# Feed-forward layer moved into the scan's segments, with the copies, softplus sums and norm steps rearranged

### What does this kernel compute?

```python
def _L1_attn_ref(...):                       # x: 2 x 2048 x 256, D_INNER 512, D_STATE 16
    xz = x @ W_in
    x_b, z = jnp.split(xz, 2, axis=-1)
    xc = _silu(causal_conv4(x_b) + conv_b)
    proj = xc @ W_xproj                      # 16 + 16 + 16 columns
    delta = jax.nn.softplus(delta_raw @ W_dt + b_dt)
    A_bar = jnp.exp(delta[..., None] * A)
    Bx = delta[..., None] * B_in[:, :, None, :] * xc[..., None]
    h = a_t * h + bx_t                       # the scan over the tokens
    y_t = jnp.einsum('bds,bs->bd', h, c_t) + D_param * xc_t
    return (y * _silu(z)) @ W_out

def _L1_ffn_ref(x, W1, b1, W2, b2):          # 256 -> 1024 -> 256
    def _quantize(W):
        gamma = jnp.mean(jnp.abs(W))
        return jnp.clip(jnp.round(W / (gamma + EPS)), -1.0, 1.0)
    h = jax.nn.relu(jnp.einsum('bsd,fd->bsf', x, _quantize(W1)) + b1)
    return jnp.einsum('bsf,df->bsd', h, _quantize(W2)) + b2

x = _layernorm(x + _L1_attn_ref(x, ...))
x = _layernorm(x + _L1_ffn_ref(x, ...))
```

### What was edited?

The feed-forward layer has no phase of its own any more. Its steps for a segment are placed among the units of the next two segments of the scan: "turn" (transpose of the normed rows) and "turned" (its copy), "h" (8 up products, now f32, of 512 columns), "relu" (on ScalarE), "y" (8 down products, f32), "F", "LN2", "root2", "last" (sum, second norm, written to the output). The last segments' steps follow the scan. The weights are loaded during the combine phase, and summed and rounded by VectorE ahead of the first scan, in f32. The three-way bf16 split and the intermediate x3_rows are gone.

The drive is written straight into the ring h in which the scan then works in place, the decay ring in PSUM has 2 buffers and not 4, y_ps has one bank and not two, and b_sb one copy and not two. ScalarE's steps stand some units later than the TensorE products that they read. Of the softplus, VectorE's three steps over 128 x 2048 go to GpSimd, as 12 steps of 128 x 512 for a segment, and ScalarE has one step more of 128 x 2048 ("back") and two steps for each T product (Abs and Relu). The norm's Newton step is three scalar_tensor_tensor forms and not four operations.

```diff
@@ layernorm_scale @@
-    dve.tensor_tensor(nr, var, rough, ALU.mult).then_inc(b["newton"], 1)
-    dve.wait_ge(b["newton"], n * 4 + 2)
-    dve.tensor_tensor(nr2, nr, rough, ALU.mult).then_inc(b["newton"], 1)
-    dve.wait_ge(b["newton"], n * 4 + 3)
-    dve.tensor_scalar(nr, nr2, -0.5, 1.5, ALU.mult, ALU.add).then_inc(b["newton"], 1)
-    dve.wait_ge(b["newton"], n * 4 + 4)
-    dve.tensor_tensor(rstd, rough, nr, ALU.mult).then_inc(b["rstd_done"], 1)
+    dve.wait_ge(b["newton"], n * 3 + 1)
+    dve.scalar_tensor_tensor(nr, var, -0.5, rough, ALU.mult, ALU.mult).then_inc(b["newton"], 1)
+    dve.wait_ge(b["newton"], n * 3 + 2)
+    dve.scalar_tensor_tensor(nr2, nr, 1.0, rough, ALU.mult, ALU.mult).then_inc(b["newton"], 1)
+    dve.wait_ge(b["newton"], n * 3 + 3)
+    dve.scalar_tensor_tensor(rstd, nr2, 1.5, rough, ALU.add, ALU.mult).then_inc(b["rstd_done"], 1)
...
@@ constants and the table of steps @@
-DRING = 4
+DRING = 2
...
 SSM_STEPS = {
-    "PE": [(3, "O", 0), (7, "O", 1), (11, "X", 0), (11, "direct", 0), (13, "X", 1), (15, "X", 2), (17, "X", 3), (21, "Z", 0),
-           (23, "Z", 1), (23, "P", 0), (25, "T", 0), (27, "T", 1), (27, "direct", 1), (29, "T", 2), (31, "T", 3),
-           (35, "Z", 2), (37, "Z", 3), (43, "direct", 2), (59, "direct", 3)],
-    "ACT": [(13, "X", 0), (15, "X", 1), (17, "X", 2), (19, "X", 3), (22, "silu", 0), (23, "Z", 0),
-            (25, "Z", 1), (26, "P", 0), (28, "T", 0), (30, "T", 1), (32, "T", 2), (34, "T", 3),
-            (36, "abs", 0), (36, "exp", 0), (37, "Z", 2), (38, "one", 0), (39, "Z", 3), (40, "ln", 0), (42, "silu", 1),
-            (46, "apply", 0)],
-    "DVE": [(2, "skip", 3), (5, "O", 0), (9, "O", 1), (14, "conv", 0), (16, "conv", 1), (18, "skip", 0), (18, "conv", 2),
-            (20, "conv", 3), (26, "P", 0), (29, "LN", 0), (33, "LN", 1), (34, "skip", 1), (42, "soft", 0), (43, "soft", 1),
-            (44, "soft", 2), (50, "skip", 2)],
-    "Pool": [(36, "root", 0), (50, "u", 0), (50, "u", 1), (50, "u", 2), (50, "u", 3)],
+    "PE": [(0, "y", 2), (1, "X", 0), (2, "h", 4), (4, "X", 1), (4, "y", 3), (4, "X", 2), (5, "direct", 0), (7, "X", 3),
+           (7, "h", 5), (9, "O", 0), (13, "O", 1), (15, "y", 4), (16, "P", 0), (16, "h", 6), (16, "y", 5), (17, "T", 0),
+           (17, "h", 7), (20, "T", 1), (21, "T", 2), (21, "T", 3), (25, "y", 6), (25, "y", 7), (30, "direct", 1), (30, "Z", 0),
+           (33, "Z", 1), (38, "direct", 2), (38, "Z", 2), (40, "turn", 0), (41, "Z", 3), (44, "h", 0), (48, "y", 0),
+           (50, "h", 1), (53, "direct", 3), (55, "h", 2), (58, "y", 1), (60, "h", 3)],
+    "ACT": [(1, "relu", 3), (6, "X", 0), (8, "X", 1), (9, "relu", 4), (10, "X", 2), (11, "X", 3), (12, "relu", 5),
+            (14, "gate", 0), (16, "silu", 0), (22, "relu", 6), (22, "P", 0), (24, "T", 0), (24, "relu", 7), (26, "T", 1),
+            (27, "T", 2), (29, "T", 3), (30, "exp", 0), (32, "one", 0), (34, "back", 0), (35, "Z", 0), (38, "ln", 0),
+            (40, "Z", 1), (42, "apply", 0), (42, "Z", 2), (46, "turned", 0), (49, "relu", 0), (54, "last", 0), (58, "relu", 1),
+            (60, "Z", 3), (60, "relu", 2)],
+    "DVE": [(2, "skip", 3), (8, "conv", 0), (9, "conv", 1), (11, "conv", 2), (13, "O", 0), (14, "conv", 3), (16, "O", 1),
+            (17, "LN", 0), (19, "LN", 1), (21, "P", 0), (22, "skip", 0), (30, "F", 0), (33, "F", 1), (37, "skip", 1),
+            (38, "LN2", 0), (40, "LN2", 1), (50, "skip", 2)],
+    "Pool": [(19, "root", 0), (37, "lost", 0), (37, "lost", 1), (39, "part", 0), (39, "lost", 2), (41, "lost", 3),
+             (41, "root2", 0), (43, "part", 1), (44, "part", 2), (45, "part", 3), (49, "delta", 0), (50, "delta", 1),
+             (51, "delta", 2), (52, "delta", 3), (54, "u", 0), (60, "u", 1), (62, "u", 2), (63, "u", 3)],
 }
-SSM_BEHIND = ("O", "LN", "root", "apply")
-SSM_OWN = ("direct",)
+SSM_BEHIND = ("O", "LN", "root", "apply", "turn", "turned")
+SSM_LATE = ("F", "LN2", "root2", "last")
+SSM_OWN = ("direct", "gate")
+FK_BEHIND = {"h": 4, "relu": 3, "y": 2}
...
@@ mamba_phase, order of the segments @@
             body.start()
-            segment(body, engine, 0, 0, False, True)
-            with loop(0, NSEG // 2 - 1) as r:
-                segment(body, engine, r * 2 + 1, 1, True, True)
-                segment(body, engine, r * 2 + 2, 0, True, True)
-            segment(body, engine, NSEG - 1, 1, True, False)
+            segment(body, engine, 0, 0, 0, True)
+            segment(body, engine, 1, 1, 1, True)
+            with loop(1, NSEG // 2 - 1) as r:
+                segment(body, engine, r * 2, 0, 2, True)
+                segment(body, engine, r * 2 + 1, 1, 2, True)
+            segment(body, engine, NSEG - 2, 0, 2, True)
+            segment(body, engine, NSEG - 1, 1, 2, False)
             for _, *x in SSM_STEPS[engine]:
-                if place(x) == "behind":
+                if place(x) == "late":
+                    body.late(x, NSEG - 2, 0)
+                elif place(x) == "behind":
                     body.behind(x, NSEG - 1, 1)
+            for _, *x in SSM_STEPS[engine]:
+                if place(x) == "late":
+                    body.late(x, NSEG - 1, 1)
 
...
-        def segment(body, engine, n, v, behind, ahead):
+        def segment(body, engine, n, v, before, ahead):
             for k in range(UNITS):
                 body.unit(n, v, k, ahead)
                 for at, *x in SSM_STEPS[engine]:
-                    if at == k and place(x) == "behind" and behind:
+                    if at == k and place(x) == "late" and before >= 2:
+                        body.late(x, n - 2, v)
+                    if at == k and place(x) == "behind" and before >= 1:
                         body.behind(x, n - 1, 1 - v)
                     if at == k and place(x) == "own":
                         body.own(x, n, v)
...
@@ TensorE @@
                         pe.wait_ge(hc_done, n * QUADN + q + 1)
-                        if g == 0 and not (isinstance(n, int) and n == 0 and c < 2):
-                            pe.wait_ge(skip_done, n * CH + c - 1)
+                        if g == 0 and not (isinstance(n, int) and n == 0 and c == 0):
+                            pe.wait_ge(skip_done, n * CH + c)
                         for j in range(JS):
-                            mm = pe.matmul(y_ps[j * NJ:(j + 1) * NJ, c % 2], adds[:], hc[:, j],
-                                           start=(g == 0), stop=(g == GROUP_S - 1))
+                            mm = pe.matmul(y_ps[j * NJ:(j + 1) * NJ], adds[:], hc[:, j], start=(g == 0), stop=(g == GROUP_S - 1))
                         mm.then_inc(add_done, 1)
 
...
                             if c == 0:
                                 pe.wait_ge(rest_done, n + 1)
                                 pe.wait_ge(raw_done, n + 1)
+                            elif c == 1:
+                                if not isinstance(n, int) or n >= 3:
+                                    pe.wait_ge(relu_done, n * FK - 2 * FK)
                             else:
-                                pe.wait_ge(pre_done, n * CH + c)
-                            pe.matmul(f_ps[:], w_dt[BCROWS:BCROWS + DR, c * P:(c + 1) * P], d_raw[BCROWS:BCROWS + DR],
-                                      start=True, stop=True).then_inc(t_filled, 1)
+                                pe.wait_ge(pre_done, n * CH + c - 1)
+                            pe.matmul((f_ps, g_ps)[c % 2][:], w_dt[BCROWS:BCROWS + DR, c * P:(c + 1) * P],
+                                      d_raw[BCROWS:BCROWS + DR], start=True, stop=True).then_inc(t_filled, 1)
 
...
+                    def late(self, x, n, v):
+                        kind, c = x
+                        if kind == "h":
+                            if c:
+                                pe.wait_ge(relu_done, n * FK + c)
+                            else:
+                                pe.wait_ge(turned, n + 1)
+                                if not (isinstance(n, int) and n == 0):
+                                    pe.wait_ge(relu_done, n * FK)
+                                else:
+                                    pe.wait_ge(quant, 8)
+                                if not isinstance(n, int) or n < NSEG - 2:
+                                    pe.wait_ge(pre_done, n * CH + 3 * CH)
+                            for k in range(KD):
+                                mm = pe.matmul(g_ps[:], f_w1[:, k, c * P:(c + 1) * P], x3T[:, k], start=(k == 0), stop=(k == KD - 1))
+                            mm.then_inc(up_done, 1)
+                        elif kind == "y":
+                            if c == 0:
+                                pe.wait_ge(turned, n + 1)
+                                for a in range(2):
+                                    pe.matmul(fy_ps[:, a], ones[0:1], f_b2[:], start=True, stop=False)
+                            pe.wait_ge(relu_done, n * FK + c + 1)
+                            for a in range(TPS):
```

(191 more changed lines are left out.)

466 lines of the change are left out of this document (134 added, 332 removed).

### Where does the old version spend its time?

One profiled execution on the slowest core, in us unless ns is written; L12 is line 12 of the kernel. 1 busy time (PEld: TensorE's weight loads), 2 busy tenths in 40 slices (PEclk: granted clock), 3 DMA queues, 4 the chain that ended last, 5 costly groups with the idle time before them and its releaser, 6 DMA issues. The chain is left out here.

```text
span 3247.7 us, 38078 instructions
## 1 busy us (share of the span) xinstructions
PE 2223.6 (68%) x10778; PEld 958.9 (30%) x10779; DVE 2193.1 (68%) x2503; ACT 1472.2 (45%) x2562; POOL 988.1 (30%) x837
## 2 busy tenths in 40 slices
PE   7479998999998582799944356464655546443787
PEld 4123332333332172466631012111111112011455
DVE  1677776877772052122243799999898989996786
ACT  3026666667667510122214354555546364532443
POOL 3000100000010003000030565656565655662554
PEclk9569999999999885899966667676766667556899
DMA  6930221123000296101152433433333433431011
GB/s 183 159 150 8 41 38 28 19 38 38 8 15 12 72 245 209 49 29 32 32 189 82 104 98 66 123 66 98 72 95 80 104 94 70 102 78 60 20 39 33
DMA packets 178905, 249.77 MB, mean 77 GB/s; under 512 B 38314, under 2 KB 105482, under 8 KB 177818
## 3 DMA queue, kind: packets, MB, share of 16 engines
q1 hardware_dynamic: 169874, 219.72, 28.8%
q10 hardware_dynamic: 5792, 19.70, 1.5%
q0 software_dynamic: 3072, 8.39, 0.8%
HBM read 175.67 MB, written 72.09 MB: 76 GB/s over the span
## 5 line engine op out<-in xcount | busy, mean ns | idle before, releaser
L452 DVE TENSOR_REDUCE att_mx<-att_mx_ps 128x1 f32<-128x1024 f32 (+5 forms) x704 | 661.9, 978 | 227.5 <-PE att_mx_ps L315 147.5
L399 ACT ACTIVATE att_prob<-att_st_ps 128x512 f32<-128x512 f32 (+3 forms) x1280 | 600.5, 536 | 401.6 <-PE att_st_ps L345 391.4
L1675 POOL TENSOR_TENSOR ssm_drive<-ssm_du_s,ssm_b_sb 128x512 f32<-128x512 f32 x512 | 652.7, 1302 | 366.9 <-DVE ssm_h L1576 350.4
L1576 DVE TENSOR_TENSOR_SCAN ssm_h<-ssm_decay,ssm_carry,ssm_drive 128x512 f32<-128x512 f32 x448 | 547.9, 1266 | 46.0 <-ACT ssm_decay L1491 43.5
L1491 ACT ACTIVATE ssm_decay<-ssm_delta_s,ssm_a_neg 128x512 f32<-128x512 f32 x512 | 346.1, 687 | 333.3 <-DVE ssm_h L1576 315.8
L328 PE MATMUL att_mx_ps<-att_ka,att_qa 96*128 96x512 bf16 (+3 forms) x1280 | 384.4, 377 | 85.7 <-DVE att_mx L452 49.2
L1401 PE MATMUL ssm_c_ps<-ssm_bc,ssmw_sel 96*128 96x512 bf16 x128 | 68.3, 534 | 517.9 <-DVE ssm_hc L1586 517.9
L345 PE MATMUL att_st_ps<-att_qa,att_ka 99*128 99x512 bf16 (+3 forms) x1280 | 380.6, 353 | 33.5 <-ACT att_prob L399 19.7
L426 POOL TENSOR_SCALAR_AFFINE_SELECT att_prob<-att_prob 128x512 f32<-128x512 f32 x128 | 81.3, 635 | 942.3 <-ACT att_prob L399 942.3
L358 PE MATMUL att_acc_ps<-att_prob,att_va 128*32 128x512 f32 (+3 forms) x2560 | 302.5, 544 | 4.9 <-POOL att_prob L426 4.9
L1586 DVE TENSOR_TENSOR ssm_hc<-ssm_h,ssm_c_ps 128x2048 f32<-128x2048 f32 x128 | 289.5, 2262 | 1.2 <-DVE ssm_h L1576 1.1
(11 more groups left out here) (207 smaller groups left out, 2733.8 us busy)
## 6 DMA issues: line engine op xcount, KB each, us to landing
ssm_delta_s<-delta_rows SPq DMA_DIRECT2D x128, 256.0 KB, 4.6
ssm_du_s<-du_rows SPq DMA_DIRECT2D x128, 256.0 KB, 7.2
att_qa<-qk_parts SPq DMA_DIRECT2D x48, 256.0 KB, 9.9
moe_w<-in_ew ACTq DMA_DIRECT2D x1, 8192.0 KB, 23.1
ctx_rows<-att_num SPq DMA_DIRECT2D x32, 256.0 KB, 2.0
wo_num<-ctx_rows SPq DMA_DIRECT2D x8, 1024.0 KB, 7.1
wo_inv<-inv_rows SPq DMA_DIRECT2D x32, 256.0 KB, 9.6
moe_w<-in_ew SPq DMA_DIRECT2D x1, 8192.0 KB, 41.9
```

Source lines behind the costliest of these rows:

```text
L399: act.activation(prob[:, e % PRING, c0:SEG], st_ps[:, e % 3, c0:SEG], ACT.Exp, scale=HD ** -0.5).then_inc(exp_done, 1)
L452: dve.tensor_reduce(mx[:, heads[0]:heads[-1] + 1, i, int(t0 > 0)], src, AX.X, ALU.max).then_inc(mx_read, 1)
L1576: dve.tensor_tensor_scan(h[:, k % RING], decay[:, k % DRING], drive[:, k % RING], 0.0 if first else carry[:, k:k + 1], ALU.mult, ALU.add). ...
L1675: pool.tensor_tensor(drive[:, k % RING], du_s[:, c % 2, j], b_sb[:, v, g], ALU.mult).then_inc(drive_done, 1)
```

### How long did it take before?

| what | value |
|---|---|
| time, median of 3 | 3256.2 us (3253.03 to 3256.75) |
| the profiled execution: time, span | 3249.39 us, 3247.7 us |
| busy over the span: TensorE, VectorE, ScalarE, GpSimd | 68%, 68%, 45%, 30% |
| TensorE weight loads | 958.9 us (30%) |
| mean granted TensorE clock | 0.805 of full speed |
| share of the DMA queue that moves the most | 28.8% of 16 engines |

### What did the forecast say?

VectorE was taken to bound the scan, with the feed-forward fitting beside it: 3256 - 190 (tail) + 24 (stalls) + 12 (start) = 3102, rounded to 3105 us; range 3050 to 3180 us, 8 times in 10.

### What happened to the run time?

New time over old: 0.9378, so faster.

The changed kernel takes 3054.15 us (median of 4 executions, 3048.74 to 3062.81); the kernel before 3256.47 us beside it. The ratio is 0.9378, with a 95% interval of 0.9349 to 0.9406: 6.2% faster.

The account below looks back on a forecast made before the run.

Parts of the forecast that it names:

- the tail: After the last scan: of 285.5 us, nearly all feed-forward, an estimated 95 us stay, so 190 us go.
- the start: Before the first scan: GpSimd's softplus and the weights' rounding come first, adding 12 us.
- the rounding: In the forecast total: the sum of 3102 us was rounded to 3105 us.
- The products on TensorE: Each scan segment: up products add 22 us, down matmuls 19 us; TensorE about 126 of 145 us with transpose and bias.
- The rival: Scan: TensorE's granted clock falls when work is spread out; 168 us a segment, about 3270 us; only slower overall given, 0.04.
- The scan stage: Scan segments: VectorE still bounds them and its stalls grow, 3 us on each, 24 us in all.
- The step that VectorE's waits for ScalarE grow: Scan: with two decay buffers ScalarE's big steps hold VectorE up more often; part of 3 us a segment.
- The step that GpSimd's softplus steps delay some drives: Scan: GpSimd's twelve softplus steps make some of its drives late; part of 3 us a segment.
- The step that VectorE has 131 us of work in a segment: Scan segment: VectorE loses three softplus steps, some 2.3 us each, gains sum and norm, about 5 us: 131 us.

### Why was the prediction right, and where its terms were off?

The prediction was 3105 us, in a range of 3050 to 3180 us, and faster with a chance of 0.94; measured were 3054 us. The direction was right, the size near the lower edge of the range: the gain was forecast at 151 us and is 202 us. Of the 51 us between forecast and measurement, the tail makes 16, the start 12, the scan 11 and the rounding 3; some 8 lie between the two profiled executions, 194 us apart, and the medians.

**The main cause** is the one forecast: the feed-forward layer left its own phase at the end of the kernel and runs beside the scan, in time that TensorE had free. With the feed-forward alone put back in its own phase, and all else as changed, the kernel took 3223.2 us; the changed kernel takes 3054.2 us, so this part is worth 169 us of the 202, given that the rest of the change is there. By the traces of those two, it took 210 us off what follows the scan (288.5 to 78.7 us) and cost 39 us in the scan (1124.1 to 1163.4 us). The rest of the change gave 34 us by itself (3223.2 us, against 3257.6 us of the kernel before in the runs beside it). The parts do not simply add up: with ScalarE's steps placed close behind the products that they read, the feed-forward's move gains nothing, as told below under the stalls.

**The tail**: predicted 95 us left, measured 78.7 us. The mechanism was right and the term, which was given without a sum, too large. In the series of the last segment an up product and a down product together take 3.44 us, at a mean granted clock of 0.89 in the tail; by the prediction's own prices, from rows of the scan at 0.68, the pair is 2.7 + 2.4 = 5.1 us. Over eight pairs that is 13 us of the 16.

**The products on TensorE**: predicted 22 us a segment for the up products and 19 us for the down products, measured 157.5/8 = 19.7 and 145.9/8 = 18.2 us. TensorE's busy time in a stretch of 145 us was put at 126 us and is 108 us. The rival, that TensorE falls to its lower level (1.2 GHz) when the work is spread out and then sets the segment, did not come. The busier TensorE was granted more: 0.78 to 0.82 on average in the scan's steady stretches, where it had been 0.67 to 0.71. Most of its old products became cheaper with it, such as the input products, 156.9 us where they had cost 175.2 us.

**The scan stage**: predicted 3 us of stalls more a segment, 24 us in all, and no term for VectorE's work; the stage became 12.8 us longer. That this is of the predicted order is luck, as two steps were wrong and their errors cancel: the stalls fell, VectorE's idle time going from 71.3 to 41.9 us, and its work grew by 42.2 us.

- The step that VectorE's waits for ScalarE grow when the scan's decays, which ScalarE writes, have two buffers and not four was wrong. They fell from 46.5 to 2.5 us. It rested on a wait of 4.0 us at 2343.2 us that was put down to a table load and a large step of ScalarE's. ScalarE's timeline before shows otherwise: the decay that this scan waited for stood behind a Z copy (ScalarE's copy of one of TensorE's Z products), before which ScalarE stood 5.9 us, and the table load came after it.

```profile
2341.88 0.60 ACT L1518 ACTIVATE ssm_sz<-ssm_f_ps 128x512 f32<-128x512 f32 x1 [5.88 <-PE ssm_f_ps L1438]
2342.37 0.69 ACT L1491 ACTIVATE ssm_decay<-ssm_delta_s,ssm_a_neg 128x512 f32<-128x512 f32 x1
2343.08 1.28 ACT L1548 ACT_TABLE_LOAD   x1
```

Seven such waits, each right behind a Z copy that had waited for TensorE, make 20.1 of the 46.5 us. The other 26.4 us do stand behind table loads and steps of 128 x 2048. The kernel before with its decay ring halved took 3255.1 us, no different from 3257.6: depth was not what it lacked. ScalarE works in its program order, so a copy placed too soon behind its product holds back the decays that stand after it. In the changed kernel ScalarE mostly comes to a copy when the product is done. With the copies and the feed-forward's relu steps put back two units (scans of 512 tokens) behind their products, VectorE waited 213.4 us for decays and the kernel took 3252.7 us, as slow as before the change. With only the copies put back it took 3129.0 us. So the feed-forward moved into the scan with its steps placed close would have brought nothing. That the large steps of ScalarE now hold back no decay either comes with their new places in the table, which no run tests alone.
- The step that GpSimd's softplus steps delay some drives (its products for the scan) had the right sign: VectorE's waits for drives within the scan grew from 2.7 to 24.4 us. But 20 us of them stand at the starts of segments, where GpSimd waited for the load of B, of which the change keeps one copy; the prediction had no such term.
- The step that VectorE has 131 us of work in a segment, a little less than before, was wrong too. It has 1121.5/8 = 140.2 us, against 134.9 us. The softplus sums did leave (48.8 us over the scan stage), and that mattered: with the sums back on VectorE the kernel took 3100.1 us, 46 us more. But the second norm and its sum cost 7.6 us a segment and not 5 (45.5 us over the stage), and steps that were there before became slower: the convolution's by 17.7 us over the scan stage (mean 910 to 1122 ns), the splitting of B and C into bf16 parts by 17 us (its two casts from 414 and 417 to 961 and 1373 ns), and the first norm's small steps by 12.5 us (14.6 to 27.1 us). The last section shows what the slow ones have in common.

**The start**: predicted 12 us, measured none; the first scan starts at 1811.6 us in both kernels. GpSimd's sums take longer than VectorE's (14.0 against 6.9 us), but their first two thirds do not need ScalarE's Ln. They began at 1777.1 us, where VectorE's had begun at 1783.0 us behind the Ln, so delta was ready at 1791.1 us, against 1789.9 us before. From there to the first scan it took 20.5 us, where it had been 21.7 us; the du rows are now stored block by block, and the first load waits for one store of four. VectorE's rounding of the weights, 1791.0 to 1802.5 us, fell into that wait; with the feed-forward in its own phase, and so without this rounding, the first scan started at 1813.1 us, no sooner. The equality to a tenth is partly luck, as the first scan starts between 1809.1 and 1820.3 us in the traced kernels.

**The norm's Newton step** was not priced. With its four old operations the changed kernel took 3059.2 us, which is not told apart from 3054.2 us.

### What carries over to other kernels?

A phase that one engine bounds can have room for a later phase's work on the others. One price to look up is what the moved work adds to the engine that bounds it, here second norm and sum on VectorE, not the products on TensorE. On an engine that works in order and feeds the bounding one, place each step that reads another engine's result so late that the result is there. A ring's depth is no measure of this: four decay buffers in place of two changed nothing in the kernel before (whether they would help with the steps placed close was not run). When small terms are estimated for a scan like this one, count the busy time and the waits each for themselves, as they may move in opposite directions.

### What did the runs show of the hardware that was not expected?

VectorE's small steps on 128 x 4 elements take 0.16 us when GpSimd is idle and 1.19 to 1.21 us in the middle of its run of drives, and each of them in a row takes that long anew. In the changed kernel's tail, where GpSimd is idle, the same three Newton steps:

```profile
2998.49 0.16 DVE L1008 SCALAR_TENSOR_TENSOR ssm_ln_nr<-ssm_ln_var,ssm_ln_rough 128x4 f32<-128x4 f32 x1 [1.24 <-DVEq L1004]
2998.68 0.16 DVE L1010 SCALAR_TENSOR_TENSOR ssm_ln_nr<-ssm_ln_nr,ssm_ln_rough 128x4 f32<-128x4 f32 x1
2998.88 0.16 DVE L1012 SCALAR_TENSOR_TENSOR ssm_ln_rstd<-ssm_ln_nr,ssm_ln_rough 128x4 f32<-128x4 f32 x1
```

The 1.2 us are about one of GpSimd's drives (a run of four is 4.94 us), as if each step waited for the running one to end; that it does is read from the times and not tested. The Trainium skill, "SBUF — State Buffer", section "Who interferes with whom", says that a VectorE instruction with two inputs in SBUF contends with a GpSimd instruction that reads SBUF. The traces agree: 1.19 us beside GpSimd, 0.16 us without, while the scan, whose decay comes from PSUM, takes 1266 ns in both kernels. With the four old operations a tensor_scalar, which has one input, took 1.20 us too; the same section counts tensor_scalar among the forms that can take the port pair that VectorE shares with GpSimd.

It works in both directions. At the start, where VectorE rounds the weights while GpSimd multiplies du, VectorE's steps over 128 x 2048 take 2.17 to 2.40 us and then 1.23 us once GpSimd is done, and GpSimd's four take 7.89 us where they had taken 4.92 us. The convolution's steps became slower in the same way. Of its 84 steps in the scan stage, 14 took over 1 us before the change and 36 after it. All of these ran while GpSimd was multiplying; the others took 0.75 us on average in both kernels. In the changed kernel, three steps with GpSimd idle take 2.30 us together; of the next three, two run beside its four drives and all three take 3.93 us:

```profile
2420.94 2.30 DVE L1738 SCALAR_TENSOR_TENSOR ssm_xc<-ssm_xb,ssmw_conv_w,ssm_xc 128x512 f32<-128x512 f32 x3
2426.70 5.40 POOL L1834 TENSOR_TENSOR ssm_h<-ssm_du_s,ssm_b_sb 128x512 f32<-128x512 f32 x4 [9.38 <-DVE ssm_hc L1715]
2429.50 3.93 DVE L1738 SCALAR_TENSOR_TENSOR ssm_xc<-ssm_xb,ssmw_conv_w,ssm_xc 128x512 f32<-128x512 f32 x3
```

What brings more of them beside GpSimd was not tested. The mean is the same 1122 to 1124 ns with the softplus sums on either engine and with the feed-forward in or out of the scan, which leaves the drives, now made in one run after each product with C, and the steps' new places.
